# Second attention of a two-layer block: keys turned during the last expert period, stacks built through DRAM, weight transposes spread over five groups

**Trace summary.** How to read it: one execution, slowest core, us unless ns; L and a number is a source line. 1 busy time by engine, 2 the same in 40 slices (tenths; PEclk the granted TensorE clock), 3 DMA queues, 4 the chain that set the end, 5 groups by cost and what they waited for, 6 DMA issues and landing times.

```text
span 1052.6 us, 18329 instructions
## 1 busy us (share of the span) xinstructions
PE 914.6 (87%) x6039; PEld 667.4 (63%) x6039; DVE 751.7 (71%) x1312; ACT 422.5 (40%) x687; POOL 361.6 (34%) x475
## 2 busy tenths in 40 slices
PE   4799999998867799999999999999934678777997
PEld 4355555565535578888888888888732455555775
DVE  6778878788764667996799679964745588855554
ACT  4266666565544233323232323232222144335443
POOL 7745555463033032333333233322363333313000
PEclk9699999999977899999999999999965799989999
DMA  6323232231002183232423241122036989830001
GB/s 184 110 71 99 59 97 77 76 102 56 24 13 80 33 211 105 66 96 78 104 61 104 64 105 63 61 60 72 1 121 77 103 89 98 93 33 2 21 21 40
DMA packets 75991, 79.74 MB, mean 76 GB/s; under 512 B 20202, under 2 KB 61450, under 8 KB 74394
## 3 DMA queue, kind: packets, MB, share of 16 engines
q1 hardware_dynamic: 72042, 76.47, 32.2%
q10 hardware_dynamic: 3888, 2.49, 0.8%
HBM read 56.02 MB, written 9.73 MB: 62 GB/s over the span
## 4 chain that ended last, share of the span: by engine, by line
PE 69%; DVE 12%; DMA 8%; POOL 5%; issue 4%; ACT 1%; SPq 1%; DVEq 0%; ACTq 0%; POOLq 0%
PE psum L1695 12%; PE psum L1697 12%; PE psum L1696 12%; PE psum L1628 6%; PE psum L1614 4%; PE psum L1977 4%; DMA Qst<-max_rows 4%; PE psum L1586 3%; DVE row_max L1113 3%; DMA Qg<-rows_m 2%; PE psum L1839 2%; PE psum L1842 2%; PE psum L1948 2%; PE psum L1601 2%; DVE maxg L1453 2%
## 5 line engine op out<-in xcount | busy, mean ns | idle before, releaser
L686 POOL TENSOR_TENSOR hid_lo<-hid,hid_hi 128x512 fp32r<-128x512 f32 x96 | 127.0, 1324 | 315.8 <-ACT hid_hi L943 315.8
L1113 DVE TENSOR_REDUCE row_max<-psum 128x2 f32<-128x512 f32 x256 | 159.9, 683 | 25.1 <-PE psum L1586 24.5
L1695 PE MATMUL psum<-XT_hi,wgu_hi 128*128 128x512 f32 x384 | 155.0, 404 | 0.1
L1697 PE MATMUL psum<-XT_hi,wgu_lo 128*128 128x512 f32 x384 | 150.7, 392 | 0.0
L1696 PE MATMUL psum<-XT_lo,wgu_hi 128*128 128x512 f32 x384 | 150.0, 391 | 0.0
L874 ACT ACTIVATE probs<-psum 128x1024 f32<-128x1024 f32 x128 | 124.6, 1022 | 56.1 <-PE psum L1614 55.9
L951 ACT ACTIVATE silu_g<-psum 128x512 f32<-128x512 f32 x96 | 57.4, 598 | 192.0 <-PE psum L1697 189.7
L1259 DVE TENSOR_TENSOR gated<-psum,silu_g 128x512 f32<-128x512 f32 x96 | 66.1, 688 | 86.7 <-PE psum L1697 62.6
L1586 PE MATMUL psum<-Kst,Qst 96*128 96x256 bf16 x512 | 93.3, 287 | 13.1 <-DMA Kst<-st_scratch 7.4
L1614 PE MATMUL psum<-Qst,Kst 128*128 128x256 bf16 x512 | 80.4, 282 | 14.7 <-DMA Qst<-max_rows 14.0
L1267 DVE TENSOR_TENSOR hid<-gated,share 128x512 f32<-128x512 f32 x96 | 80.2, 837 | 3.7 <-DMA share<-comb_scratch 3.5
(11 more groups left out here) (279 smaller groups left out, 1694.5 us busy)
## 6 DMA issues: line engine op xcount, KB each, us to landing
share<-comb_scratch SPq DMA_DIRECT2D x64, 192.0 KB, 3.0
share<-comb_scratch SPq DMA_DIRECT2D x64, 128.0 KB, 3.1
st_scratch<-parts SPq DMA_DIRECT2D x16, 384.0 KB, 2.7
Qg<-parts_g SPq DMA_DIRECT2D x48, 128.0 KB, 6.2
Kg<-parts_g SPq DMA_DIRECT2D x48, 128.0 KB, 6.7
share<-comb_scratch SPq DMA_DIRECT2D x64, 64.0 KB, 2.7
Qst<-st_scratch SPq DMA_DIRECT2D x16, 192.0 KB
Kst<-st_scratch SPq DMA_DIRECT2D x16, 192.0 KB
```

The source lines that it names most:

```text
L686: nc.gpsimd.tensor_tensor(hid_lo[:, rs % 3, :], hid[:, rs % 2, :], hid_hi[:, rs % 3, :].bitcast(FP32), ALU.subtract).then_inc(hid_lo_done, 1)
L1113: nc.vector.tensor_reduce(row_max[:, h, :], front_bank(n + h).rearrange("p (t m) -> p t m", t=2), AX.X, ALU.max).then_inc(front_used, 1)
L1695: mm(out_ap, w_hi_ap, m_hi, start=first, stop=False)
L1697: return mm(out_ap, w_lo_ap, m_hi, start=False, stop=final)
```

**Timings so far.**

- time, median of 3 runs: 1051.2 us (1049.54 to 1051.51)
- the profiled execution's own time, and its span: 1054.29 us, 1052.6 us
- busy over the span: TensorE, VectorE, ScalarE, GpSimd: 87%, 71%, 40%, 34%
- last expert period, 687 to 777.3 us: TensorE, VectorE, ScalarE, GpSimd busy: 82.0, 53.1, 22.6, 29.9 of 90.3 us
- 790 to 810 us: TensorE busy, granted clock, DMA share: 7.8 of 20 us, 0.50, 0.74
- 880 to 900 us: TensorE, VectorE, GpSimd busy, granted clock, DMA share: 15.6, 17.1, 6.6 of 20 us, 1.00, 0.86
- a unit of four transposes (line 1878) in the chain of waits: 0.54 us
- last value chunk's transposes on TensorE, first matmul of the `ffn` stage: end 957.2 us, start 963.97 us
- last NF4 operation on `q_value` (line 1381) begins: 683.9 us, takes 2.28 us

**Task.**

```python
x = x + tanh(g_xattn[0]) * attention0(norm(x), ctx)      # 16 heads over the features, rotary
x = x + tanh(g_ffn[0])   * experts(norm(x))              # 32 experts, top 8, computed densely
x = x + tanh(g_xattn[1]) * attention1(norm(x), ctx)      # 16 heads of 16, causal, k = v = ctx
x = x + tanh(g_ffn[1])   * ffn(norm(x))                  # 704 wide, weights through an NF4 round trip
```

**Patch.** Keys no longer go with the queries. ScalarE turns the context of group i in step i of the last expert period, TensorE transposes it, VectorE and GpSimd split it, and one DMA stores the three parts to DRAM; queries of the first two groups follow at the end of that period, and later ones one unit per turn. Three DMAs per stack then read the rows back, a term that stands several times being read by a broadcast. Constants are built before the experts. The turning back of pairs 5 to 7 is interleaved with the first row scores. The nine weight units take two places in each turn. The last multiplication and the addition to `X` of each batch move from VectorE to GpSimd.

```diff
-        ORDER1 = "s0 r0 r1 l- r2 o- s1 r3 r4 v0 r5 r6 s2 r7 q0 v1 l s3 m q1 v2 o v3".split()
+        ORDER1 = "s0 r0 r1 l- r2 r3 o- s1 r4 r5 v0 r6 r7 s2 q v1 l m s3 v2 o v3".split()
+        LEAD1 = "r0 r1 b5 r2 r3 b6 r4 r5 b7 r6 r7 m q".split()
...
+            spread = {"v1": (2 * g,), "m": (2 * g + 1,)}
+            order = [w for u in ORDER1 for w in [u] + [f"w{k}" for k in spread.get(u, ()) if k < 9]]
+            for u in order if g >= 0 else LEAD1:
...
 # SyncE
                     load_shares(p, i)
+                    if p + 1 == PERIODS and i == 5:
+                        for w in range(3):
+                            sp.wait_ge(q_done, NF4_OPS * (w + 1))
+                            sp.dma_start(w_scratch[w], q_value[:, w, :]).then_inc(q_stored, 16)
+                    if p + 1 == PERIODS and i == 8:
+                        sp.wait_ge(w_psum, 6 * PERIODS)
+                        for k in range(4):
+                            sp.dma_start(C1[:, 4 * k:4 * k + 4, :], ctx_in[4 * k:4 * k + 4].rearrange("b s n -> s b n")).then_inc(c1_loaded[k], 16)
...
-            sp.wait_ge(acc_done, ACC_ALL)
-            for i in range(4):
-                sp.dma_start(C1[:, 4 * i:4 * i + 4, :], ctx_in[4 * i:4 * i + 4].rearrange("b s n -> s b n")).then_inc(c1_loaded[i], 16)
+            def store_unit(u):
+                sp.wait_ge(kq_split, u + 1)
+                if u:
+                    sp.wait_ge(kq_stored, 16 * u)
+                dst = k_scratch[u] if u < GROUPS else g_scratch[u - GROUPS]
+                sp.dma_start(dst.rearrange("i d (h x) -> (d h) i x", h=L1_HEADS // 2),
+                             parts_g[:, u % 2].rearrange("p i k b s -> p i (k b s)")).then_inc(kq_stored, 16)
+            def read_stack(n, st, scratch, repeated, u):
+                sp.wait_ge(kq_stored, 16 * (u + 1))
+                for t, terms in RUNS:
...
+                    sp.dma_start(st[n % 3][rows].rearrange("p h b s -> p (h b s)"), src).then_inc(g_stack[n % 3], 16)
             sp.wait_ge(q_stored, 48)
+            for u in range(GROUPS):
+                store_unit(u)
+                if u == 0:
+                    read_stack(0, Kg, k_scratch, 1, 0)
+            store_unit(GROUPS)
+            read_stack(0, Qg, g_scratch, 0, GROUPS)
+            store_unit(GROUPS + 1)
...
+            sp.wait_ge(down_done, PERIODS * STEPS)
+            read_stack(1, Qg, g_scratch, 0, GROUPS + 1)
+            read_stack(1, Kg, k_scratch, 1, GROUPS + 1)
             for g in TURNS1:
...
-                    for t, (i, j) in enumerate(TERMS):
-                        rows = slice(L1_HD * t, L1_HD * (t + 1))
-                        sp.dma_start(Qg[rows, n % 3].rearrange("d (h k) b s -> d h (k b s)", k=2),
-                                     hi_g[:, n % 2, i, 0:2].rearrange("p k b s -> p (k b s)")).then_inc(g_stack, 16)
-                        sp.dma_start(Kg[rows, n % 3].rearrange("d (h k) b s -> d h (k b s)", k=2),
-                                     hi_g[:, n % 2, j, 2:4].rearrange("p k b s -> p (k b s)")).then_inc(g_stack, 16)
+                    sp.wait_ge(gmax_rows, 16 * (n - 1))
+                    read_stack(n, Qg, g_scratch, 0, GROUPS + n)
+                    read_stack(n, Kg, k_scratch, 1, GROUPS + n)
 # GpSimd
+            def split_unit(u):
+                unit_read(pool, u)
+                res = res_g[:, u % 2]
+                mid, low = (parts_g[:, u % 2, i].rearrange("p k b s -> p (k b s)") for i in (1, 2))
+                nc.gpsimd.tensor_copy(mid, res).then_inc(kq_step, 1)
+                pool.wait_ge(kq_step, u + 1)
+                nc.gpsimd.tensor_tensor(low, res, mid, ALU.subtract).then_inc(kq_split, 1)
...
-            pool.wait_ge(acc_done, ACC_ALL)
-            nc.gpsimd.memset(mask_qk[:], 0.0).then_inc(a1_consts, 1)
...
-            nc.gpsimd.memset(Kg[:].rearrange("p g h b s -> p (g h b s)").bitcast(FP32)[MAXROW:MAXROW + 3], TWO_ONES).then_inc(a1_consts, 1)
...
+            def add_heads(b):
+                pool.wait_ge(g_scale, b + 1)
+                num = num_g[:, b % 2]
+                nc.gpsimd.tensor_tensor(num, num, rden_g[:, b % 2].unsqueeze(2).to_broadcast([128, L1_HEADS, L1_HD]), ALU.mult).then_inc(x1_step, 1)
+                pool.wait_ge(x1_step, b + 1)
+                nc.gpsimd.tensor_tensor(X[:, b, :], X[:, b, :], num.rearrange("p h d -> p (h d)"), ALU.add).then_inc(x1_done, 1)
             for g in TURNS1:
+                if g >= 1:
+                    add_heads(PER_GROUP * g - 1)
...
+                if 0 <= g < GROUPS:
+                    add_heads(PER_GROUP * g)
                 if 0 <= g + 1 < GROUPS:
                     value_tile(PER_GROUP * (g + 1) + 1)
             for i in range(4):
                 rstd_of(4 * i, 4, 3 * B + 4 * i + 4, 12 + i)
 # ScalarE
+            def turn_keys(n):
+                if n == 0:
+                    act.wait_ge(q_stored, 48)
+                else:
+                    act.wait_ge(kq_psum, n)
+                for b in range(PER_GROUP):
+                    k = PER_GROUP * n + b
+                    act.wait_ge(c1_loaded[k // 4], 16)
+                    nc.scalar.copy(by_head(b), heads_of(C1[:, k, :])).then_inc(kq_turned, 1)
...
+                    if rp + 1 == PERIODS:
+                        if i < GROUPS:
+                            turn_keys(i)
+                        if i == 10:
+                            turn_queries(0)
 # VectorE
+            def read_early(u):
+                dve.wait_ge(kq_psum, u + 1)
+                read_unit(u, bank(4)).then_inc(kq_res, 1)
...
+                        if 1 <= i <= GROUPS:
+                            read_early(i - 1)
...
-                        link1(nc.vector.tensor_tensor(num_g[:], num_g[:], rden_g[:].unsqueeze(2).to_broadcast([128, L1_HEADS, L1_HD]),
-                                                      ALU.mult))
-                        link1(nc.vector.scalar_tensor_tensor(X[:, b, :], num_g[:].rearrange("p h d -> p (h d)"), tanh_g[:, 1:2],
-                                                             X[:, b, :], ALU.mult, ALU.add))
...
+                        nc.vector.tensor_scalar(rden_g[:, b % 2], rden_g[:, b % 2], tanh_g[:, 1:2], None, ALU.mult).then_inc(g_scale, 1)
+                        if b:
+                            statistics_1(b - 1)
 # TensorE
+            def write_early(u):
+                if u:
+                    pe.wait_ge(kq_res, u)
+                write_unit(u, bank(4)).then_inc(kq_psum, 1)
...
+                        if 1 <= i <= GROUPS:
+                            write_early(i - 1)
...
             pe.wait_ge(acc_done, ACC_ALL - 2)
+            back(4)
             for r in (3, 2, 1):
                 project_down(PERIODS * STEPS - r, PERIODS * STEPS - r)
-            for pair in BACK[None]:
-                back(pair)
+            write_early(GROUPS + 1)
...
             for g in TURNS1:
-                if g == -1:
-                    write_weights()
```

More of the change, by code:

```diff
@@ L117, in program, with quant_sb @@
         ones_f = sb("ones_f", [128, 128])
-        q_w = sb("q_w", [NSUPER, 3, SUPER], BF16)
-        q_value = sb("q_value", [NSUPER, 3, SUPER], BF16)
-        q_step = sb("q_step", [NSUPER, SUPER], BF16)
+        mask_qk = sb("mask_qk", [128, 4, 128], BF16)
+        mask_kq = sb("mask_kq", [128, 4, 128], BF16)
+        later = sb("later", [128, 128])
+        count = sb("count", [128, 1])
+        floor = sb("floor", [128, 1])
+        Vg = sb("Vg", [128, 2, L1_HEADS, 32])
+        quant = ctx.enter_context(ExitStack())
+        def quant_sb(name, shape, dt):
+            return quant.enter_context(nc.sbuf_tensor(name, shape, dt))
+        q_w = quant_sb("q_w", [NSUPER, 3, SUPER], BF16)
+        q_value = quant_sb("q_value", [NSUPER, 3, SUPER], BF16)
+        q_step = quant_sb("q_step", [NSUPER, SUPER], BF16)
+        quant.close()
+        Qg = [sb("Qg0", [STACK + 3, L1_HEADS, PER_GROUP, S], BF16)]
+        Kg = [sb("Kg0", [STACK + 3, L1_HEADS, PER_GROUP, S], BF16)]
+        parts_g = sb("parts_g", [128, 2, 3, 2, PER_GROUP, S], BF16)
+        res_g = sb("res_g", [128, 2, 2 * PER_GROUP * S])
+        by_heads = sb("by_heads", [128, 2 * PER_GROUP * S])
         q_scaler = sb("q_scaler", [NSUPER, 3, SCALERS], BF16)
@@ L133, in program @@
         comb_scratch = nc.dram_tensor("comb_scratch", (EXPERTS, T), FP32).ap()
+        k_scratch = [nc.dram_tensor(f"k_scratch{i}", (3, L1_HD, L1_HEADS * PER_GROUP * S), BF16).ap() for i in range(GROUPS)]
+        g_scratch = [nc.dram_tensor(f"g_scratch{i}", (3, L1_HD, L1_HEADS * PER_GROUP * S), BF16).ap() for i in range(GROUPS)]
         w_scratch = [nc.dram_tensor(f"w_scratch{i}", (NSUPER, SUPER), BF16).ap() for i in range(3)]
@@ L236, in program @@
         phase = ctx.enter_context(ExitStack())
-        XCg = tmp("XCg", [128, 2, PER_GROUP, 4, 128])
-        C1 = tmp("C1", [128, B, D])
[L239 to L247, removed]
+        out_g = tmp("out_g", [128, 2, 512])
+        num_g = tmp("num_g", [128, 2, L1_HEADS, L1_HD])
```

(191 more changed lines are left out.)

146 lines of the change are left out of this document (64 added, 82 removed).

**After the run.** New time over old: 0.978, so faster.

The changed kernel takes 1026.7 us (median of 4, 1025.9 to 1028.8) against 1050.4 us before (median of 4): ratio 0.978, interval 0.976 to 0.980, 23.6 us less. The profiled executions differ by 28.5 us in their spans (1052.6 and 1024.1). The profiled execution of before took 1054.3 us, some 4 us over its median; one turn of the attention, 927.1 to 946.6 us, ran at a granted clock of 0.82 in it, after TensorE had waited for 2.7 us for the maxima, which makes about 2.7 us of that.

The account below looks back on a forecast made before the run. TensorE was taken to bound the kernel up to the last expert sum and in the turns, VectorE the lead. Lead and last period net -24 us, turns -12, hand-over +6: sum -30, 1021 us, range 1008 to 1036.

Parts of the forecast that it names:

- the lead: Last expert sum to first row scores: bound by VectorE, scores about 24 us behind the experts instead of 51, 27 us less.
- VectorE's work, 16 us: In the lead: eight row maxima, three pairs of additions with statistics and one query unit take about 16 us.
- The maximum chain and its DMA: In the lead, after VectorE's work: some 6 to 9 us before scores start.
- The last period: Last expert period: pays 5 us and perhaps 2 us, gets some 4 us back; with the lead, net -24 us.
- 5 us of transposes: Last expert period: ten units of four transposes at 0.54 us on a full TensorE cost 5 us.
- 2 us of ScalarE waits: Last expert period: ScalarE waits perhaps 2 us for the stored NF4 weights and the loaded context.
- pair 4: End of the experts: moving pair 4 ahead of the last projections gives some 4 us back.
- A turn: Attention: a turn falls from 17.1 to 15.4 us with TensorE the bound; seven turns give -12 us.
- longer DMA rows: Attention turns: stacks in longer rows land the maxima sooner than the 1.75 us per turn that TensorE waited.
- The hand-over: Last turn to next stage: rstd, normalisations, transposes and split follow GpSimd's last addition instead of overlapping the turn, +6 us.
- The feared stalls in the last period: Part of the strongest slower case (1057 us): ScalarE and VectorE stall on the context and PSUM bank, costing 20 us.

**Why the prediction held in size, and where its steps missed.**

Forecast were 1021 us, between 1008 and 1036; measured were 1026.7 us, 23.6 us faster. **The main cause is that the first group's stacks are ready when the experts end**: the first query stack lands 1.0 us behind the last expert sum instead of 34, and from that sum to the landing of the first maxima 19.3 us pass instead of 51.3, a gain of 32 us, of which 11 us are paid back in the last expert period. Building only the constants earlier, on the kernel before, shortened this gap by 7.5 us; what was left in it was the serial chain of added pairs, rstd, splits, twelve DMA issues and their landing. The change puts the stacks under the experts and runs the additions of three pairs between the first row maxima; how the other 24.5 us divide between these two was not tried. Step by step:

- *The time from the last expert sum to the first maxima, the lead, shrinks by 27 us, from 51 to 24, bound by VectorE.* Right in mechanism, 32 us in size: 19.3 us were left. The term that was too large is VectorE's work, 16 us: row maxima, added pairs and statistics began 1.9 us behind the last sum and took 11.0 us, without a gap on VectorE. By the trace of before, eight maxima and three pairs come to 12.0 us, and the query unit that was counted too is read behind the maxima. The maximum chain and its DMA took the other 6.4 us, within the 6 to 9 allowed.
- *The last period pays 5 us of transposes and 2 us of ScalarE waits, and 4 us come back with pair 4 turned back ahead of the last projections: +3 us.* This step failed in size: it cost 11.2 us up to the last sum. Pair 4 did give back what was said: from the last projection to the end of the last sum 1.3 us pass instead of 5.9, pair 5 having left that place too. The waits failed. ScalarE did not wait for the stored weights or the context. VectorE did wait, for its two buffers of parts: GpSimd split each key unit only behind the `hid_lo` of the same step number, which runs three steps behind VectorE, so splits and stores came late, and VectorE stood for 9.4 us and 5.7 us behind stores. TensorE was idle for 7.5 us waiting for units to be read or turned, and its busy time grew by 7.1 us. With the splits moved ahead of `hid_lo`, and nothing else changed, these 7.5 us fell to 0.4, the added busy time to 5.6 us, and the kernel took 1017.1 us.
- *A turn falls from 17.1 to 15.4 us, with TensorE the bound.* The number held: 107.8 us for seven turns, 15.4 each, of which TensorE was busy for 94.2 us in all. The reason was wrong in one half. The prediction let longer DMA rows bring the maxima sooner; with the stacks of groups 2 to 7 read in 1 KB packets again the kernel took 1026.1 us and its turns 107.0 us, no slower. The Trainium skill (DMA: Bandwidth & Descriptors, Specifications) puts the least transfer for full rate at 512 bytes; 1 KB and longer rows at 56.6% and 53.4% of the DMA engines for about 10 MB agree with it.

  Nor does the DMA load as such set the turn, nor the reading of units: with the old order and the constants built early, a turn took 16.70 us at a DMA share of 0.89 and VectorE busy for 14.4 us, and the last one, which reads no unit, 16.85 us at 0.11 and 10.8.

  The runs point to what stands on VectorE ahead of the next row maxima: in the old order the multiplication, the addition and the statistics of a batch lay between two of them. VectorE's relief was the larger half: with the last multiplication and the addition back on it the turns took 113.5 us and the kernel 1032.6 us. The Trainium skill (GPSIMD Engine Reference, 4.1 Engine selection) advises VectorE for elementwise work, GpSimd taking about twice as long with two inputs; the trace agrees in direction, with 621 ns on GpSimd for the multiplication of 128x256 and 727 ns for the addition, where VectorE took 425 ns for each when they were given back to it. The place of the maxima ahead of the last scores gave 2.5 us in the trace, too little for the timing to show.

  Of the 13.1 us about 2.7 are the one turn of before at a clock of 0.82, which took 19.5 us where the same turn in the kernel with early constants took 16.85. Against that kernel, whose seven turns in the old order took 115.8 us, the gain is 8.0 us, and 5.7 and 2.5 account for it if they add up; the 2.4 us by which the other turns of before were longer stay open. So the forecast of 12 us was met in part by luck.
- *The hand-over loses 6 us, as GpSimd adds the last batch before it computes any rstd of the next stage.* Right: 5.5 us, and 0.9 us more in the next stage, whose first 24 matmuls took 8.24 us instead of 7.32. In both kernels they began at a lowered clock: before, TensorE had waited for 2.4 us just ahead of them, and the granted clock was 0.61 and 0.54 in their first two stretches of 2 us; after, it had waited for 6.9 and 1.5 us, and the clock was 0.50, which is 1.2 GHz, for the first 4.4 us. With three of the four rstd put ahead of the last additions the hand-over took 15.5 us and the kernel 1021.6 us.

By the traces the sum is -28.5 us against the forecast -30; the timed difference is smaller because the profiled execution of before was slower than its median. The two missed sizes, 5 us more gained in the lead and 8 us more lost in the last period, nearly cancelled, and that was luck. The feared stalls in the last period came, but on the buffers of parts and not on the context or the PSUM bank, and they cost TensorE 7.5 us, not 20.

**What to carry to other kernels.**

Moving a stage's preparation under the stage before it pays by the whole serial chain that stood between them, but the moved work enters in-order engines: look where each engine stands in that loop, and put the release of a buffer where its engine is due, not under the same step number. Here an engine that ran three steps behind held two buffers too long. The same goes for a DMA queue: look what stands ahead of the store that frees a buffer. When work goes to a free engine at the end of a stage, check what that engine owes the next stage. And ask of a busy engine not how much it does in a turn, but what it does ahead of the result that the others wait for.

**What the runs showed of the hardware that was not expected.**

Building the stacks from SBUF to SBUF took far more DMA time per byte than reading them from DRAM did, in packets of about 1 KB both times: 8.30 MB at 87.3% of the sixteen engines over 90 us before, 10.33 MB (stores to DRAM included) at 56.6% with the padded DRAM layout, that is (share x 90 x 16 / MB) 151 against 79 engine-us per MB. While the stacks were built before, 21 of 40 slices of 2.25 us show 106 to 112 GB/s. Besides the source, the rows written differ: before, each DMA wrote 16 rows that follow one another, in the padded layout most wrote every second or third row of 32 or 48. Which of these makes the difference was not tried.

VectorE's multiplication of 128x256 in the kernel before took 1.21 to 1.22 us in each of the five turns in which GpSimd's subtraction for a split began 0.2 us ahead of it and ran beside it, and 0.42 us in the same turns for the other batch, with GpSimd idle. The 0.82 us that the prediction took from the rows is the mean of the two. Given back to VectorE in the changed kernel, the multiplication took 0.425 us each time, so that experiment returned less than the change had taken away. That GpSimd's operation slows VectorE's is read from the times; it was not tried alone.
